# Embedding tower on one core: the gathers' ids loaded first, weight chunks asked for later, fewer dummy multiplications

## The chip, the cores and the metric

One Trainium2 chip, one of its cores. The metric is device time in microseconds (us) of one execution, lower is better; times compared here are medians of several executions.

## What is computed

Of 32 embedding tables one row each is looked up per batch row (512 batch rows, 64 numbers per row). Every pair of the 32 fields (496 pairs) is contracted with its own 64x64 matrix, and the 496 numbers per batch row go through a linear layer and a small network:

```python
e = jnp.stack([tbl_f[ids[:, f]] for f in range(32)], axis=1)     # (512, 32, 64)
rows, cols = np.triu_indices(32, k=1)
pij = jnp.einsum('bpe,dpe,bpd->bp', e[:, rows, :], kernel, e[:, cols, :])
z = pij @ W.T + b                                                # (512, 256)
h = jnp.concatenate([z, dense_ctx], axis=1)
h = jnp.maximum(h @ W_top1 + b_top1, 0.0)
h = jnp.maximum(h @ W_top2 + b_top2, 0.0)
y = h @ W_top3
```

## The kernel before, in words

The batch is worked in two halves of 256 rows, one after the other. Fields go two by two: 16 couples, c = 0 to 15. A couple's rows are brought to emb with four gathers per half (2 fields x 2 blocks of 128 batch rows, L449, one indirect DMA each, issued one after the other by GpSimd, which is POOL in the profile), turned by TensorE (L642) and copied to et by ScalarE (L467). Four fields (couples 0 and 1) of the first half are not gathered: VectorE compares their ids, broadcast to all partitions, with row numbers (L567, eight one-hot blocks), and TensorE multiplies the one-hot blocks with the whole tables (look_up, L623), which SyncE and ScalarE load into tbl.

Each half has 62 steps. A step multiplies one couple with up to four blocks of the pair matrices: a pair step is 8 matmul records at L683, a rows step 4 at L669, a diags step 16 at L676. VectorE multiplies the result with the other couple's embeddings (L551, L534); TensorE sums those products over the partitions (L698), or ScalarE sums them (L482). After each step the semaphore t_ready is raised by one. The order of all work is written out once in PLAN (make_plan), and every engine follows it in order.

The pair matrices come in 16 chunks of 512 KB (kw, eight slots); the two halves load them anew, 32 loads in all, by SyncE at L409. Before chunk k SyncE waits (L423) until t_ready has reached the chunk's first step less CHUNK_LEAD, and at least 1 (L423), and until the slot is free (L426). Behind chunk 11 (MLP_LOAD_CHUNK) SyncE issues nine loads of the later layers' weights (L430): 256 + 256 + 1536 + 512 + 512 KB and four of 1 to 2 KB. All of SyncE's transfers go out in order on one queue (q1). In the first half chunk 11 is first used at step 42, chunk 12 at step 46, chunk 13 at step 47, chunk 14 at step 53; chunk 25 at step 97 and chunk 26 at step 96, both counted over the two halves.

At the start SyncE loads ids_and_rows (128 x 544 bytes: the gathers' ids, and the row numbers that the one-hot compare needs), then tbl of couple 0; ScalarE loads ids_all (the four looked-up fields' ids, broadcast from one row to 128 partitions) and tbl of couple 1. TensorE multiplies the identity with itself 14 times (WARM_UPS, L715), and ahead of the couples 2, 3, 4 and 6 another 6, 6, 4 and 6 times (KEEP_BUSY, L637). One such multiplication of f32 is two matmul records.

```python
if k >= FIRST_CHUNKS:
    sp.wait_ge(t_ready, max(chunk_steps(k)[0] - CHUNK_LEAD, 1))
...
for _ in range(KEEP_BUSY.get(first, 0) if h == 0 else 0):
    nc.tensor.matmul(ps[:, TP, 0:P], ident[:, :], ident[:, :], start=True, stop=True)
for x in range(count):
    c = first + x
    pe.wait_ge(gathered[h][c], 16 * 2 * HBT)
```

Of the kernel before, what the change touches and what calls it, by code (L numbers as in the profile page):

```python
# [7 lines left out]
F32 = mybir.dt.float32  # L8
F32R = mybir.dt.float32r
I32 = mybir.dt.int32  # L10
# [5 lines left out]
P = 128  # L16
BATCH = 512
BT = BATCH // P
HALVES = 2
HB = BATCH // HALVES  # L20
HBT = BT // HALVES
FIELDS = 32
# [11 lines left out]
FIELD_ORDER = LOOKED_UP_FIELDS + tuple(f for f in range(FIELDS) if f not in LOOKED_UP_FIELDS)  # L34
LOOKED_UP = len(LOOKED_UP_FIELDS) // 2
LOOKUP_BLOCKS = 8

QUADS = COUPLES // 4
CHUNKS = 16
CHUNK_COLS = 1024  # L40
CHUNK_SLOTS = 8
FIRST_CHUNKS = 2
CHUNK_LEAD = 16
MLP_LOAD_CHUNK = 11


# [7 lines left out]

DVE_ROWS_AT = ((0, 3, 11, 15), (0, 2, 3, 7, 10, 12, 13, 14, 20, 21))

WARM_UPS = 14

KEEP_BUSY = {2: 6, 3: 6, 4: 4, 6: 6}
T_SLOTS = 3  # L60
SUM_STEPS = 4
SUM_LAG = 3
# [241 lines left out]
    return rows  # L304


def build(nc, ids, ids_t, lookup_tables, tables, k_chunks, w_t, b_pair, w1, w1_dense, b1, w2, b2, w3, dense_t, out):
    with ExitStack() as ctx:
        def sb(name, shape, dt=F32):
            return ctx.enter_context(nc.sbuf_tensor(name, shape, dt))  # L310

        def sem(name):
            return ctx.enter_context(nc.semaphore(name))

        ids_and_rows = sb("ids_and_rows", [P, FIELDS * BT + LOOKUP_BLOCKS], I32)
        emb = sb("emb", [P, BT, FIELDS * D])
        et = sb("et", [P, COUPLES, BATCH])
        kw = sb("kw", [P, CHUNK_SLOTS * CHUNK_COLS])
# [3 lines left out]
        pij = sb("pij", [P, HALVES, W_CHUNKS, HB])  # L322
# [12 lines left out]
        w3_sb = sb("w3_sb", [P, H2M])  # L335
        y_sb = sb("y_sb", [1, BATCH])

        ids_sb = ids_and_rows[:, 0:FIELDS * BT].rearrange("p (f b) -> p f b", b=BT)
        row_of = ids_and_rows[:, FIELDS * BT:].bitcast(F32)


        z = emb[:, 0, 0:ZM * HB].rearrange("p (m b) -> p m b", b=HB)
        h1 = emb[:, 0, ZM * HB:(ZM + H1M) * HB].rearrange("p (m b) -> p m b", b=HB)
# [2 lines left out]

        tbl = emb[:, HBT:BT, :].rearrange("p t (c x) -> p (t c) x", c=2)[:, 0:LOOKED_UP]
        onehot = [prod[:, c, :, :] for c in range(LOOKUP_BLOCKS)]
        ids_all = pij[:, :, :, :].rearrange("p h c b -> p (h c) b")[:, 0:2 * LOOKED_UP, :].bitcast(I32)

        ps = ctx.enter_context(nc.psum_tensor("ps", [P, 8, BATCH], F32))
        ACC, TP = 6, 7
# [9 lines left out]
        ids_loaded = sem("ids_loaded")  # L362
        mlp_loaded = sem("mlp_loaded")
        gathered = [[sem(f"gathered{h}_{c}") for c in range(COUPLES)] for h in range(HALVES)]
        chunk_loaded = [sem(f"chunk_loaded{c}") for c in range(CHUNK_SLOTS)]
        lookup_ids_loaded = sem("lookup_ids_loaded")
        tables_loaded = [sem(f"tables_loaded{c}") for c in range(LOOKED_UP)]
        onehot_ready = sem("onehot_ready")
        looked_up = sem("looked_up")
# [29 lines left out]
        def chunk_steps(k):  # L399

            h, c = divmod(k, CHUNKS)
            own = [i for i, step in enumerate(STEPS[h]) if step[3] // 8 == c]
            return h * N_STEPS + own[0], h * N_STEPS + own[-1]

        @block.sync
        def _(sp):
            def load_chunk(k):
                slot = k % CHUNK_SLOTS
                sp.dma_start(kw[:, slot * CHUNK_COLS:(slot + 1) * CHUNK_COLS],  # L409
                             k_chunks[k % CHUNKS]).then_inc(chunk_loaded[slot], 16)  # L410

            sp.dma_start(ids_and_rows[:, :], ids).then_inc(ids_loaded, 16)
            sp.dma_start(tbl[:, 0], lookup_tables[0]).then_inc(tables_loaded[0], 16)
            mlp_loads = [
                (w1d_raw[:, :], w1_dense), (dense_raw[:, :], dense_t),
                (w_sb[:, :, :, :], w_t), (w1_sb[:, :, :], w1[0:D1, :].rearrange("(o p) m -> p o m", p=P)),
                (w2_sb[:, :, :], w2.rearrange("(k p) m -> p k m", p=P)),
                (bp_sb[:, :], b_pair), (b1_sb[:, :], b1), (b2_sb[:, :], b2), (w3_sb[:, :], w3),
            ]

            for k in range(HALVES * CHUNKS):
                if k >= FIRST_CHUNKS:
                    sp.wait_ge(t_ready, max(chunk_steps(k)[0] - CHUNK_LEAD, 1))  # L423
                if k >= CHUNK_SLOTS:

                    sp.wait_ge(t_ready, chunk_steps(k - CHUNK_SLOTS)[1] + 1)  # L426
                load_chunk(k)
                if k == MLP_LOAD_CHUNK:
                    for load in mlp_loads:
                        sp.dma_start(*load).then_inc(mlp_loaded, 16)  # L430
            sp.wait_ge(y_ready, HALVES)
            sp.dma_start(out.rearrange("b o -> o b"), y_sb[:, :]).then_inc(stored, 16)
            sp.wait_ge(stored, 16)
# [19 lines left out]

        @block.scalar
        def _(act):
            act.dma_start(ids_all.rearrange("p f b -> p (f b)"), ids_t.broadcast_to([P, 2 * LOOKED_UP * HB])
                          ).then_inc(lookup_ids_loaded, 16)
            act.dma_start(tbl[:, 1], lookup_tables[1]).then_inc(tables_loaded[1], 16)
            for item in PLAN:
                kind, h = item[:2]  # L460
# [26 lines left out]
                elif kind == "sums" and fill_end(*item[1:]):  # L487
                    f = (item[3] - 1) // FILL_STEPS
# [28 lines left out]
        def _(dve):  # L517
# [43 lines left out]
            dve.wait_ge(sel_ready, 1)  # L561
            nc.vector.memset(sel[0:D, STRIP - 2:STRIP - 1], 1.0).then_inc(sel_ready, 1)
            nc.vector.memset(sel[D:P, STRIP - 1:STRIP], 1.0).then_inc(sel_ready, 1)
            dve.wait_ge(lookup_ids_loaded, 16)
            dve.wait_ge(ids_loaded, 16)
            for c in range(LOOKUP_BLOCKS):
                nc.vector.tensor_scalar(onehot[c], ids_all.rearrange("p (j f) b -> p j (f b)", j=2),  # L567
                                        row_of[:, c:c + 1], None, ALU.is_equal).then_inc(onehot_ready, 1)
# [2 lines left out]
            for item in PLAN:  # L571
                kind, h = item[:2]
# [27 lines left out]
        def _(pe):  # L600
# [16 lines left out]
            def look_up():  # L617
                for c in range(LOOKUP_BLOCKS):
                    for m in range(LOOKED_UP):
                        pe.wait_ge(onehot_ready, c + 1)  # L620
                        pe.wait_ge(tables_loaded[m], 16)
                        for x in range(2):
                            mm = nc.tensor.matmul(ps[x * D:(x + 1) * D, LOOKUP_BANK[m], 0:HB],  # L623
                                                  tbl[:, m, x * LOOKUP_BLOCKS * D + c * D:
                                                      x * LOOKUP_BLOCKS * D + (c + 1) * D],
                                                  onehot[c][:, m, x * HB:(x + 1) * HB],
                                                  start=(c == 0), stop=(c == LOOKUP_BLOCKS - 1))
                        if c == LOOKUP_BLOCKS - 1:
                            mm.then_inc(looked_up, 1)

            def transpose_couples(h, first, count):
                u = COUPLE_USE[h, first]
                if u:

                    pe.wait_ge(tp_taken, u)
                for _ in range(KEEP_BUSY.get(first, 0) if h == 0 else 0):
                    nc.tensor.matmul(ps[:, TP, 0:P], ident[:, :], ident[:, :], start=True, stop=True)  # L637
# [75 lines left out]
            pe.wait_ge(ident_ready, 1)  # L713
            for _ in range(WARM_UPS):
                nc.tensor.matmul(ps[:, TP, 0:P], ident[:, :], ident[:, :], start=True, stop=True)  # L715
# [108 lines left out]
```

## Time and profile before

| what | us |
|---|---|
| median of 3 runs (234.9 to 236.77) | 236.57 |
| the profiled execution | 236.42 |
| its span, first to last instruction | 234.4 |
| TensorE (PE) busy in the span | 221.6 (95%) |
| VectorE (DVE), ScalarE (ACT), GpSimd (POOL) busy | 173.3, 122.1, 115.2 |

The span leaves out 2.0 us around the instructions. All times in the rows below are us from the span's start. PE's matmuls are pipelined, so its busy share is no measure of its peak; what counts is where it waits.

### The profile page before, as it was taken

To read this page: it belongs to the slowest core of one execution; us is meant where nothing else is said; L and a number is where in the kernel's file an instruction comes from. 1 tells how busy PE (TensorE), PEld (TensorE's weight loads), DVE (VectorE), ACT (ScalarE), POOL (GpSimd) and SP (SyncE) were. 2 spreads that over 40 slices of the span, in tenths; PEclk is the share of its full clock that TensorE was granted. 3 is DMA by queue.
4 is the path that set the end of the run, shared out by engine and by line. 5 is a ranking of instruction groups with operands and counts; after the bars stand their busy time and mean duration, and the time that the engine had idled before them with its cause. 6 is when DMAs were issued, how large, how long until landed. Compare 5 with 4: busy or idle time off the path is not lost.

```text
span 234.4 us, 4616 instructions
## 1 busy us (share of the span) xinstructions
PE 221.6 (95%) x1532; PEld 132.1 (56%) x1532; DVE 173.3 (74%) x160; ACT 122.1 (52%) x880; POOL 115.2 (49%) x126
## 2 busy tenths in 40 slices
PE   7798797999999999999999989999999999999996
PEld 7676555554554555554665446464544746564583
DVE  0902565589999789988898970989999999597020
ACT  2011001004969953997759433949893692785121
POOL 1777777777777777777777777760000000000000
PEclk9999999999999999999999999999999999999999
DMA  5715731433499825444337141333232200000000
GB/s 180 296 29 171 239 113 29 132 107 112 119 303 370 298 69 177 114 120 125 106 66 257 28 120 23 112 122 95 89 108 76 89 0 3 1 0 3 0 0 0
DMA packets 10857, 25.79 MB, mean 110 GB/s; under 512 B 3154, under 2 KB 3794, under 8 KB 10707
## 3 DMA queue, kind: packets, MB, share of 16 engines
q1 hardware_dynamic: 6706, 20.53, 25.4%
q0 software_dynamic: 3840, 3.94, 8.0%
q10 hardware_dynamic: 288, 1.05, 1.4%
q8 instruction: 12, 0.20, 0.3%
q14 instruction: 11, 0.08, 0.1%
HBM read 25.50 MB, written 0.00 MB: 109 GB/s over the span
## 4 chain that ended last, share of the span: by engine, by line
PE 76%; POOL 10%; issue 5%; DMA 4%; DVE 3%; ACT 3%; DVEq 0%
PE ps L683 27%; PE ps L698 15%; PE ps L669 15%; POOL emb L449 10%; PE ps L707 5%; PE ps L676 3%; PE ps L642 3%; PE ps L753 3%; PE ps L763 3%; DMA ids_and_rows<-in_ids 2%; DMA emb<-in_tbl,ids_and_rows 2%; ACT row_prod L482 1%; DVE prod L551 1%; PE ps L771 1%; DVE row_sums L556 1%
## 5 line engine op out<-in xcount | busy, mean ns | idle before, releaser
L449 POOL DMA_INDIRECT emb<-in_tbl,ids_and_rows x120 | 114.5, 954 | 41.0 <-issue 36.3
L551 DVE TENSOR_TENSOR prod<-ps,et 128x1024 f32<-128x1024 f32 x80 | 95.0, 1216 | 33.5 <-PE ps L683 33.3
L482 ACT ACTIVATE row_prod<-row_prod 128x64 f32<-128x64 f32 x416 | 99.4, 244 | 2.5 <-DVE row_prod L534 2.4
L683 PE MATMUL ps<-et,kw 64*128 64x256 f32 x640 | 83.6, 389 | 3.5 <-issue 2.1
L683 PEld LDWEIGHTS ps<-et,kw 64*128 64x128 f32 x640 | 60.2, 186 | 38.4 <-issue 35.3
L482 ACT ACTIVATION_READ_ACCUMULATOR row_prod<-row_prod 128x1 f32 x416 | 79.2, 190 | 0.0
L534 DVE TENSOR_TENSOR row_prod<-ps,emb 128x1024 f32<-128x1024 f32 x40 | 48.6, 1215 | 3.3 <-PE ps L669 3.2
L669 PE MATMUL ps<-kw,et 64*128 64x512 f32 x160 | 42.6, 608 | 0.2 <-DVE prod L551 0.2
L698 PE MATMUL ps<-prod,sel 128*32 128x512 f32 x336 | 41.0, 599 | 0.0
L467 ACT ACTIVATE et<-ps 128x256 f32<-128x256 f32 (+1 forms) x21 | 9.9, 470 | 46.2 <-PE ps L642 46.2
L698 PEld LDWEIGHTS ps<-prod,sel 128*32 128x32 f32 x336 | 8.9, 109 | 22.8 <-issue 14.5
L669 PEld LDWEIGHTS ps<-kw,et 64*128 64x128 f32 x160 | 14.3, 186 | 6.7 <-issue 5.5
L556 DVE TENSOR_REDUCE row_sums<-row_prod 128x16 f32<-128x1024 f32 x14 | 16.7, 1207 | 0.0
L642 PE MATMUL ps<-ident,emb 128*128 128x128 f32 x60 | 11.0, 289 | 3.3 <-DMA emb<-in_tbl,ids_and_rows 1.6
L707 PE MATMUL ps<-pij,w_sb 128*128 128x256 f32 (+2 forms) x48 | 12.5, 399 | 0.1
L546 DVE TENSOR_TENSOR prod<-ps,et 64x1024 f32<-64x1024 f32 x8 | 9.8, 1222 | 3.1 <-PE ps L676 3.1
L642 PEld LDWEIGHTS ps<-ident,emb 128*128 128x128 f32 x60 | 6.3, 141 | 9.9 <-issue 6.1
L707 PEld LDWEIGHTS ps<-pij,w_sb 128*128 128x128 f32 (+2 forms) x48 | 8.3, 188 | 5.0 <-issue 3.5
L567 DVE TENSOR_SCALAR prod<-pij,ids_and_rows 128x1024 f32<-128x1024 int32 x8 | 5.5, 760 | 4.9 <-DMA ids_and_rows<-in_ids 4.9
L505 ACT ACTIVATE emb<-ps,b_sb 128x256 f32<-128x256 f32 x6 | 2.8, 473 | 12.0 <-PE ps L753 12.0
L490 ACT ACTIVATE pij<-ps 128x512 f32<-128x512 f32 x4 | 2.4, 597 | 11.8 <-PE ps L698 11.8
L623 PE MATMUL ps<-prod,emb 128*64 128x256 f32 x64 | 7.1, 380 | 1.4 <-DMA emb<-in_lookup_tables 1.4
(39 smaller groups left out, 87.1 us busy)
## 6 DMA issues: line engine op xcount, KB each, us to landing
kw<-in_k_chunks SPq DMA_DIRECT2D x32, 512.0 KB, 3.5
emb<-in_tbl,ids_and_rows POOLq DMA_INDIRECT x120, 2.5
w_sb<-in_w_t SPq DMA_DIRECT2D x1, 1536.0 KB
w_sb<-in_w SPq DMA_DIRECT2D x2, 512.0 KB
pij<-in_ids_t ACTq DMA_DIRECT2D x1, 512.0 KB, 5.0
emb<-in_lookup_tables ACTq DMA_DIRECT2D x1, 512.0 KB, 7.2
emb<-in_lookup_tables SPq DMA_DIRECT2D x1, 512.0 KB, 7.3
w1d_raw<-in_w_dense SPq DMA_DIRECT2D x1, 256.0 KB
```

The source lines that it names most:

```text
L449: pool.indirect_dma_start(emb[:, bt, (2 * c + x) * D:(2 * c + x + 1) * D], None, tables[f], bass.IndirectOffsetOnAxis(ids_sb[:, f, bt:bt + ...
L467: nc.scalar.activation(et[:, item[2]:item[2] + item[3], cols(h)], ps[:, TP, 0:item[3] * HB].rearrange("p (c b) -> p c b", b=HB), ACT.Copy) ...
L482: last = nc.scalar.activation(pairs, pairs, ACT.Copy, accum_out=row_sums[:, h * HBT + STEPS[h][i][4], row:row + 1])
L534: nc.vector.tensor_tensor(row_prod[:, r % ROW_SLOTS, :, :], t, e, ALU.mult).then_inc(prod_ready, 1)
L546: last = nc.vector.tensor_tensor(to[own], t[own], e, ALU.mult)
L551: nc.vector.tensor_tensor(to, t, e, ALU.mult).then_inc(prod_ready, 1)
L556: nc.vector.tensor_reduce(row_sums[:, h * HBT + STEPS[h][i][4], at:at + 16], row_prod[:, slot, :, :].rearrange("p j (x d) -> p (j x) d", d=D),
L642: last = nc.tensor.transpose(ps[:, TP, x * HB + b * P:x * HB + (b + 1) * P], emb[:, h * HBT + b, 2 * c * D:2 * (c + 1) * D], ident[:, :])
L669: last = nc.tensor.matmul(t[:, jj, :], et[own, n, tile], kw[own, own_at * P:(own_at + 4) * P], start=True, stop=True)
L683: last = nc.tensor.matmul(t[:, jj, x * HB:(x + 1) * HB], kw[own, (own_at + x) * P:(own_at + x + 1) * P], et[own, n, cols(h)], start=True, ...
L698: last = nc.tensor.matmul(ps[STRIP * (x % 4):STRIP * (x % 4 + 1), ACC, :], sel[:, STRIP - 2 - 2 * at:2 * STRIP - 2 - 2 * at], prod[:, PROD ...
L707: mm = nc.tensor.matmul(banks("z_early", h)[:, m, 0:HB], w_sb[0:rows, h, c, m * P:(m + 1) * P], pij[0:rows, h, c, :], start=(first and (c, ...
```

## The change

The load of the gathers' ids holds nothing but them (128 x 512 bytes) and stays first on SyncE's queue. The looked-up ids and the row numbers come as one array lookup_in, already repeated for every partition (128 runs of 5120 bytes), second on SyncE's queue, ahead of tbl of couple 0. ScalarE no longer loads ids; it waits for the gathers' ids before it issues its only load, tbl of couple 1. VectorE waits for lookup_in alone. CHUNK_LEAD goes from 16 to 6, WARM_UPS from 14 to 9, and the dummies ahead of couples are 5, 3 and 4 for the couples 3, 4 and 5.

```diff
-CHUNK_LEAD = 16
+CHUNK_LEAD = 6
-WARM_UPS = 14
-KEEP_BUSY = {2: 6, 3: 6, 4: 4, 6: 6}
+WARM_UPS = 9
+KEEP_BUSY = {3: 5, 4: 3, 5: 4}
...
-        ids_and_rows = sb("ids_and_rows", [P, FIELDS * BT + LOOKUP_BLOCKS], I32)
+        ids_sb = sb("ids_sb", [P, FIELDS, BT], I32)
...
-        ids_all = pij[:, :, :, :].rearrange("p h c b -> p (h c) b")[:, 0:2 * LOOKED_UP, :].bitcast(I32)
+        lookup_sb = pij[:, :, :, :].rearrange("p h c b -> p (h c b)")[:, 0:LOOKUP_COLS].bitcast(I32)
+        ids_all = lookup_sb[:, 0:2 * LOOKED_UP * HB].rearrange("p (f b) -> p f b", b=HB)
+        row_of = lookup_sb[:, 2 * LOOKED_UP * HB:2 * LOOKED_UP * HB + LOOKUP_BLOCKS].bitcast(F32)
...
-            sp.dma_start(ids_and_rows[:, :], ids).then_inc(ids_loaded, 16)
+            sp.dma_start(ids_sb[:, :, :], ids).then_inc(ids_loaded, 16)
+            sp.dma_start(lookup_sb, lookup_in).then_inc(lookup_in_loaded, 16)
             sp.dma_start(tbl[:, 0], lookup_tables[0]).then_inc(tables_loaded[0], 16)
...
-            act.dma_start(ids_all.rearrange("p f b -> p (f b)"), ids_t.broadcast_to([P, 2 * LOOKED_UP * HB])
-                          ).then_inc(lookup_ids_loaded, 16)
+            act.wait_ge(ids_loaded, 16)
             act.dma_start(tbl[:, 1], lookup_tables[1]).then_inc(tables_loaded[1], 16)
...
-            dve.wait_ge(lookup_ids_loaded, 16)
-            dve.wait_ge(ids_loaded, 16)
+            dve.wait_ge(lookup_in_loaded, 16)
```

## Rows read from the trace of the kernel before

**Rows 1.** The chain of work that ended last, by line (page).

```profile
PE ps L683 27%; PE ps L698 15%; PE ps L669 15%; POOL emb L449 10%; PE ps L707 5%; PE ps L676 3%; PE ps L642 3%; PE ps L753 3%; PE ps L763 3%; DMA ids_and_rows<-in_ids 2%; DMA emb<-in_tbl,ids_and_rows 2%; ACT row_prod L482 1%; DVE prod L551 1%; PE ps L771 1%; DVE row_sums L556 1%
```

**Rows 2.** The front of that chain in order of time: start, us, what.

```profile
0.74 5.20 DMA ids_and_rows<-in_ids
6.22 1.55 POOL emb L449
...
35.74 3.79 DMA emb<-in_tbl,ids_and_rows
```

**Rows 3.** Timeline to 40 us: start, us, engine, operation, count, idle before.

```profile
1.52 5.74 PE L715 MATMUL ps<-ident 128*128 128x128 f32 x28 [1.52 <-POOL ident L439]
...
8.68 7.13 PE L623 MATMUL ps<-prod,emb 128*64 128x256 f32 x64 [1.43 <-DMA emb<-in_lookup_tables]
...
9.37 1.02 POOL L449 DMA_INDIRECT emb<-in_tbl,ids_and_rows  x1 [0.30 <-issue]
...
16.28 1.60 PE L637 MATMUL ps<-ident 128*128 128x128 f32 x12 [0.47 <-ACT et L463]
...
19.51 0.94 POOL L449 DMA_INDIRECT emb<-in_tbl,ids_and_rows  x1 [0.30 <-issue]
...
26.32 0.44 PE L642 MATMUL ps<-ident,emb 128*128 128x128 f32 x2 [1.10 <-DMA emb<-in_tbl,ids_and_rows]
...
39.67 0.41 PE L642 MATMUL ps<-ident,emb 128*128 128x128 f32 x2 [0.52 <-DMA emb<-in_tbl,ids_and_rows]
```

**Rows 4.** DMA issues: KB each, median us from issue to landing (page).

```profile
kw<-in_k_chunks SPq DMA_DIRECT2D x32, 512.0 KB, 3.5
emb<-in_tbl,ids_and_rows POOLq DMA_INDIRECT x120, 2.5
...
emb<-in_lookup_tables SPq DMA_DIRECT2D x1, 512.0 KB, 7.3
```

**Rows 5.** Windows: PE, PEld, DVE, ACT, POOL busy, PEclk, DMA share, GB/s.

```profile
1.50:7.30 5.80, 5.74 (x28) 5.54 (x28) 1.26 (x2) 1.28 (x1) 1.08 (x1) 1.00 0.85 286
7.30:8.70 1.40, 0.02 (x2) 0.05 (x2) 1.40 (x3) 0.00 (x0) 1.09 (x2) 1.00 1.03 421
...
70.00:72.00 2.00, 2.00 (x14) 0.86 (x12) 2.00 (x3) 2.00 (x19) 1.39 (x3) 1.00 0.95 395
...
64.50:80.00 15.50, 15.50 (x114) 8.19 (x113) 14.03 (x14) 13.10 (x105) 11.84 (x13) 1.00 0.97 332
```

**Rows 6.** The chain in order of time, steps 35 and 36, then 45 and 46.

```profile
77.34 0.86 PE ps L669 x4
78.20 0.86 PE ps L683 x8
...
89.34 1.93 PE ps L683 x16
```

**Rows 7.** Timeline of SyncE: first of the nine loads, then chunk 12 and later.

```profile
63.95 0.42 SPq L430 DMA_DIRECT2D w1d_raw<-in_w_dense  x1
...
71.59 109.74 SPq L409 DMA_DIRECT2D kw<-in_k_chunks  x20
```

**Rows 8.** Line L409 in short windows: chunk 11; chunk 13; chunks 21 and 22.

```profile
L409 SPq DMA_DIRECT2D kw<-in_k_chunks x1: 328/328/328, 63.6 to 63.6; - x1
...
L409 SPq DMA_DIRECT2D kw<-in_k_chunks x1: 384/384/384, 72.2 to 72.2; - x1
...
DMA to landing us min/median/max: 9.2/9.2/9.2
...
L409 SPq DMA_DIRECT2D kw<-in_k_chunks x2: 328/356/383, 121.0 to 121.4; - x2
...
DMA to landing us min/median/max: 4.0/4.5/4.9
```

**Rows 9.** Line L715, by lines, in the windows 1.5 to 6.1 and 6.6 to 8.6.

```profile
L715 PE MATMUL ps<-ident 128*128 128x128 f32 x21 | 4.8, 429 | 1.5 <-POOL ident L439 1.5
...
L715 PE MATMUL ps<-ident 128*128 128x128 f32 x6 | 0.9, 283 | 0.0
```

More of the change, by code:

```diff
@@ L36 @@
 LOOKUP_BLOCKS = 8
+LOOKUP_COLS = (2 * LOOKED_UP + 1) * HB
 QUADS = COUPLES // 4
@@ L304, in slot_pairs, with build @@
     return rows
-def build(nc, ids, ids_t, lookup_tables, tables, k_chunks, w_t, b_pair, w1, w1_dense, b1, w2, b2, w3, dense_t, out):
+def build(nc, ids, lookup_in, lookup_tables, tables, k_chunks, w_t, b_pair, w1, w1_dense, b1, w2, b2, w3, dense_t, out):
     with ExitStack() as ctx:
@@ L336, in build @@
         y_sb = sb("y_sb", [1, BATCH])
-        ids_sb = ids_and_rows[:, 0:FIELDS * BT].rearrange("p (f b) -> p f b", b=BT)
-        row_of = ids_and_rows[:, FIELDS * BT:].bitcast(F32)
         z = emb[:, 0, 0:ZM * HB].rearrange("p (m b) -> p m b", b=HB)
@@ L365, in build @@
         chunk_loaded = [sem(f"chunk_loaded{c}") for c in range(CHUNK_SLOTS)]
-        lookup_ids_loaded = sem("lookup_ids_loaded")
+        lookup_in_loaded = sem("lookup_in_loaded")
         tables_loaded = [sem(f"tables_loaded{c}") for c in range(LOOKED_UP)]
@@ L785 @@
     w = w[:, _np.array([slot_pairs(h) for h in range(HALVES)])]
-    rows = _np.arange(P * LOOKUP_BLOCKS, dtype=_np.float32).reshape(P, LOOKUP_BLOCKS)
+    lookup_ids = a["ids"][:HB, list(FIELD_ORDER[:2 * LOOKED_UP])].T.reshape(1, -1)
+    rows = _np.zeros((P, HB), _np.float32)
+    rows[:, :LOOKUP_BLOCKS] = _np.arange(P * LOOKUP_BLOCKS).reshape(P, LOOKUP_BLOCKS)
     def table_blocks(t):
@@ L795 @@
     arrays = {
-        "ids_t": a["ids"][:HB, list(FIELD_ORDER[:2 * LOOKED_UP])].T.reshape(1, -1),
+        "lookup_in": _np.concatenate([_np.tile(lookup_ids, (P, 1)), rows.view(_np.int32)], axis=1),
         "lookup_tables": _np.stack([_np.concatenate([table_blocks(a[f"tbl_{f}"]) for f in fields_of(c)], axis=1)
                                     for c in range(LOOKED_UP)]),
-        "ids": _np.concatenate([a["ids"].reshape(BT, P, FIELDS).transpose(1, 2, 0).reshape(P, -1), rows.view(_np.int32)],
-                               axis=1),
+        "ids": a["ids"].reshape(BT, P, FIELDS).transpose(1, 2, 0),
         "k_chunks": chunk_weights(k),
```

## The prediction

> **What bounds the kernel now.** I read the page's chain by line first: five sixths of it are TensorE lines, and the only other large entry is GpSimd's gather line, L449, at 10% [rows 1]. The chain in order of time shows where that stands: everything ahead of 39.5 us. The ids land at 5.94 us (0.74 + 5.20), the first gather starts at 6.22, the gathers go on without a hole until the one issued at 35.74 lands at 39.53 [rows 2], and couple 7's transposes start at 39.67 [rows 3]. That is the 24th gather, and 23 paces fill 29.5 us, so a pace is 1.28 us: most are 0.94 of work and 0.30 of issue [rows 3]. From 39.67 on TensorE passes the chain on almost alone. So there are two stages: in front the stream of gathers decides, provided TensorE is ready for each couple; behind it TensorE, provided the chunks are there. The change touches both. I then read the timeline of the front, the windows of DMA traffic, and SyncE's queue.
>
> **The gathers start earlier.** The ids are 64 KB now, first on an idle queue, with no 512 KB load on the other queue beside them. The trace has no such load alone. Bounds: it can't be slower than today's 5.20 us [rows 2], and it takes some time above zero. The nearest row is a chunk: 3.5 us for 512 KB [rows 4], of which 1.25 us is transfer at 421 GB/s [rows 5], so 2.25 us is fixed; 64 KB more make 2.4 to 2.5. I take 2.5: landing at 3.25, first gather 0.28 later at 3.5 instead of 6.22, 2.7 us earlier. The start-up traffic now lies beside more gathers; the first one took 1.55 and the third 1.02 instead of 0.94 [rows 2, 3], so I add 0.2. The 24th gather is then issued at 33.2 and lands 2.5 us later if it is the median one [rows 4], 3.8 if it is as late as today [rows 2]: at 35.7 or 37.0. The transposes, now at 39.67, come 2.5 to 3.8 us earlier. I take 3.2.
>
> **TensorE must be ready by then.** Today it waits only 0.52 us for couple 7 and 1.10 us for couple 4 [rows 3], so an earlier stream alone would be worth half a microsecond; the dummies have to go too. They are 22 today (44 records, 1.60 us per 12 [rows 3]) and 12 afterwards (24 records): 20 records at 0.133 are 2.7 us. Couple 4's wait of 1.1 us goes as well, since the chunks that the lead of 16 asks for around the first steps no longer stand beside its gathers; even if they did, it would come 2.7 us earlier with the stream. So TensorE reaches couple 7 at 39.15 - 2.7 - 1.1 = 35.3, with the look-up where it is.
>
> The look-up starts when the tables land, 1.21 + 7.3 = 8.5 us [rows 4]; its 7.13 us follow at TensorE's pace [rows 3]. Afterwards 1.73 MB must land instead of 1.60 (64 + 640 + 512 + 512 KB). At 421 GB/s from 2.0 us on that is 6.1 us, plus half a microsecond; at 286 GB/s it is 8.5 [rows 5]. I take 8.0, half a microsecond earlier than today. VectorE's one-hot blocks no longer wait for two loads that interleave, and stay ahead of TensorE either way. So TensorE arrives at about 34.8, before the gathers' 35.7 to 37.0, and the gathers still decide. Five fewer warm-ups cost nothing in time, as TensorE stands waiting for the tables anyway. What they cover is the clock: in the first 4.8 us records are 429 ns long, behind that 283 [rows 9], 1.2 against 2.4 GHz, and nine warm-ups end at about 5.6 us, before the rise. Should the look-up begin at the lower level, it is longer by half of 4.8 us, 2.4, TensorE arrives at 37.2, and the front's gain is 2.5. With that the front gives 2.5 to 3.8 us, and 3.2 stays.
>
> **Chunks asked for six steps ahead.** From step 35 at 77.34 to step 46 at 90.2 are 11 steps, 1.17 us each [rows 6]: six steps are 7.0 us, against 3.5 us for a chunk to land [rows 4], so most chunks come in time. Chunks 25 and 26 go out as a pair, and 26 has five steps, 5.9 us; such a pair lands in 4.9 us [rows 8] plus the 0.4 us between the issues. That just fits.
>
> One place does not fit. The nine loads of 3.1 MB still hang behind chunk 11, and chunk 12 stands behind them on the same queue. Today chunk 11 goes out at 63.6 us [rows 8], and chunk 13 lands at 72.2 + 9.2 = 81.4 [rows 8]. Two chunks issued together land 0.4 + 4.9 - 4.0 = 1.3 us apart [rows 8], so chunk 12 lands at about 80.1, 16.5 us behind chunk 11's issue. Step 46, its first user, starts at 90.2 (the second of two steps in the 1.93 us from 89.34 [rows 6]): a cover of 10 us, which the lead of 16 bought. With a lead of 6 chunk 11 goes out when t_ready is 36, at the end of step 35, 78.2 us on the old scale [rows 6]. SyncE needs 8 us to issue the nine loads (63.95 to 71.59 [rows 7]), past the point where t_ready reaches 40, so the wait of chunk 12 no longer matters and the queue runs as today: 78.2 + 16.5 = 94.7 for chunk 12, while TensorE wants it at 90.2. TensorE stands for 4.5 us, with all the rest of its order behind the wait: VectorE, ScalarE and the later chunks all follow TensorE's steps. Chunk 13 lands at 96.0, before step 47, which now starts at about 97.5.
>
> Bounds: DMA is 97% busy in this stretch at 332 GB/s [rows 5], so it is bandwidth that is late. At the best window, 395 GB/s [rows 5], 4.2 MB of loads and 0.4 MB of gathers take 11.6 us, with 2.25 fixed 13.9: a wait of 1.9. The other end is chunk 13's 17.8 us: 5.8. I take 4.5, the row of this very queue. Nothing behind gives it back: from 90 us on TensorE is the chain with short waits that follow its own results.
>
> **Sum**, on the profiled execution: 236.4 - 3.2 + 4.5 = 237.7 us. That execution lies 0.15 us under the median of the runs, so it stands for them.
>
> **Rivals.**
>
> 1. The wait costs the clock too. An idle 4.5 us in the middle has no counterpart in the trace; the granted clock is 1.00 in all the windows read, where TensorE is seldom idle over 1.4 us [rows 5]. For it: the start shows that TensorE begins at the lower level after idleness and worked 4.8 us before it rose [rows 9]. The price is half of such a stretch, 2.4 us: 240.1. It decides "slower" once more than 1.2 us are lost this way. Against it: one gap may be too little. The Trainium skill, "TensorE: Matmul & The Clock Gate", section "Why this matters for your kernels", says that an idle gap between bursts of matmuls sends the clock back to its lower rate; by that rule this rival is the forecast, and no row here tests it.
>
> 2. The block of loads passes in time, because with chunk 11 asked for late nothing else is on the queue: the wait is 1.9 us or less and the front's gain stays: 236.4 - 3.2 + 1.9 = 235.1, and 233.2 with no wait at all; 234.2 between them. Against it: today's queue was as empty, and 97% busy. The Trainium skill, "DMA: Bandwidth & Descriptors", Specifications, gives a fabric ceiling of 435 GB/s; an estimate from it is 9.7 us for 4.2 MB, which with the fixed part would end about when the chunk is wanted. The measured 332 GB/s speaks against it.
>
> 3. The front doesn't move: the ids gain little because the 640 KB of lookup_in follow on the same queue, or TensorE is late at couple 7. Then the gathers end at most 1 us earlier and the wait at step 46 stands: 236.4 - 1.0 + 4.5 = 239.9. For it: today's ids landed within 0.2 us of a 512 KB load issued with them. Against it: a queue that works in order has the ids out first.
>
> **Chances.** The forecast 0.45, with its own range 236.4 to 238.9 (front 2.5 to 3.8, wait 4 to 5, the rest for the clock); rival 1 0.27; rival 2 0.15; rival 3 0.08; 0.05 for what I don't see. A measurement of this kernel can tell about 1% from no change, that is 234.2 to 238.8 us counts as the same. Below lies half of rival 2 and little else: 0.10. Above lie most of rivals 1 and 3 and the forecast's upper end: 0.33. The rest, 0.57, is within. The range 233.8 to 240.6 takes in rival 1 with some more of the clock, rival 3, and rival 2 down to a wait of 0.6 us.
>
> **What would show it.** Right: the ids land near 3.3 us and the first gather starts near 3.5; couple 7's transposes near 36.5; chunk 12's record shows some 16 us from chunk 11's issue, and TensorE's longest idle time, about 4.5 us, ends by a DMA of kw ahead of the step 46 matmuls. Rival 1: matmul records behind that gap are longer for some us than the same ones elsewhere. Rival 2: no such gap. Wrong altogether: first gather still at 6 us, or a look-up well over 7.13 us that makes TensorE late for several couples.

## The result and the profile after

| | before | changed |
|---|---|---|
| median, us | 235.83 (4 runs) | 242.24 (240.72 to 242.8, 4 runs) |
| profiled execution, us | 236.42 | 240.72 |
| its span, us | 234.4 | 238.6 |

The changed kernel is slower: ratio 1.0266, 95% interval 1.0222 to 1.031. Forecast were 237.7 us and a range to 240.6. On the medians the loss is 6.4 us. The profiled execution is the fastest of the four (mean granted clock 0.993, the others 0.979 to 0.986), and its trace shows 4.3 us of the loss (240.72 less 236.42); the other 2.1 us are in no trace.

The two traces, step by step (0 to 123, over both halves), differ by three amounts. Steps 10 to 45 start 0.85 us earlier than before (step 10 at 39.74 for 40.59). Step 46 starts 2.52 us later. Steps 47 to 123 start 4.26 us later, all of them. So the front gave 0.85, TensorE lost 3.37 ahead of step 46, and 1.74 between step 46 and step 47. From step 10 on nothing else moved.

The front, from the timeline of the changed kernel (start, us, engine, line, operation, count, idle before):

```profile
0.74 0.41 SPq L413 DMA_DIRECT2D ids_sb<-in_ids  x1
...
1.52 4.21 PE L716 MATMUL ps<-ident 128*128 128x128 f32 x18 [1.52 <-POOL ident L441]
...
2.71 0.37 ACTq L460 DMA_DIRECT2D emb<-in_lookup_tables  x1
2.96 1.10 POOL L451 DMA_INDIRECT emb<-in_tbl,ids_sb  x1 [1.49 <-DMA ids_sb<-in_ids]
...
6.59 1.12 PE L624 MATMUL ps<-prod,emb 128*64 128x256 f32 x4 [0.87 <-DVE prod L568]
...
10.51 8.62 PE L624 MATMUL ps<-prod,emb 128*64 128x256 f32 x60 [2.79 <-DVE prod L568]
...
38.78 0.44 PE L643 MATMUL ps<-ident,emb 128*128 128x128 f32 x2
```

The gathers start at 2.96 instead of 6.22 [rows 2], 3.26 us earlier. But couple 7's transposes start at 38.78 with no idle time before them: TensorE is late, not the gathers. The look-up, one piece of 7.13 us before [rows 3], is cut in two. Its records come in groups of four, in turn for couple 0 and couple 1. The first four need the tables of couple 0; the next four need those of couple 1, so that all the other sixty stand behind that wait. It is put down to VectorE (L568), whose first block, the only one needed there, had long been done; what ended it is a DMA, by the page's list of issues (KB, median us to landing):

```profile
emb<-in_lookup_tables SPq DMA_DIRECT2D x1, 512.0 KB, 4.8
emb<-in_lookup_tables ACTq DMA_DIRECT2D x1, 512.0 KB, 7.7
```

ScalarE's load, issued at 2.71, lands at 10.4 (before it went out at 1.16 and took 7.2, to 8.4). In the trace's DMA packets none of it moves before 6.5 us; from there its 0.5 MB take 3.5 us, beside 0.7 MB on SyncE's queue. The second part of the look-up then takes 8.62 us, because TensorE starts it at the lower clock. The same line in two windows, 10.4 to 14.2 and 14.6 to 19.2 us (count | busy us, mean ns of one):

```profile
L624 PE MATMUL ps<-prod,emb 128*64 128x256 f32 x18 | 4.1, 637 | 2.8 <-DVE prod L568 2.8
```

```profile
L624 PE MATMUL ps<-prod,emb 128*64 128x256 f32 x42 | 4.8, 381 | 0.0
```

Eighteen records in 4.1 us are 0.23 us each, 42 in 4.8 are 0.11: 1.2 GHz, then 2.4. The clock column of the windows (PEclk, third from the end) does not show it, as the first change on record in this trace comes at 14.45 us:

```profile
10.50:14.40 3.90, 3.90 (x19) 2.49 (x21) 0.00 (x1) 0.00 (x0) 2.99 (x4) 1.00 0.17 38
```

Now the second place, TensorE's timeline from 88 us:

```profile
88.42 1.14 PE L684 MATMUL ps<-et,kw 64*128 64x256 f32 x8
92.76 1.94 PE L684 MATMUL ps<-et,kw 64*128 64x256 f32 x8 [3.21 <-DMA kw<-in_k_chunks]
94.63 2.76 PE L699 MATMUL ps<-prod,sel 128*32 128x512 f32 x16
97.32 1.13 PE L670 MATMUL ps<-kw,et 64*128 64x512 f32 x4
```

Step 46 stands for 3.21 us until a chunk lands. Then its eight records take 1.94 us and the sixteen of the sums 2.76, where 1.14 and 1.92 are usual. In the kernel before the same two steps and the sums run on without a wait:

```profile
89.27 2.00 PE L683 MATMUL ps<-et,kw 64*128 64x256 f32 x16
91.20 1.92 PE L698 MATMUL ps<-prod,sel 128*32 128x512 f32 x16
```

SyncE's timeline, two lines of the chain in order of time (chunk 11's issue, chunk 12's way to landing) and the windows (PE, PEld, DVE, ACT, POOL busy, PEclk, DMA share, GB/s) show why:

```profile
77.77 0.43 SPq L432 DMA_DIRECT2D w1d_raw<-in_w_dense  x1
...
85.25 114.28 SPq L410 DMA_DIRECT2D kw<-in_k_chunks  x20
```

```profile
77.39 0.33 SPq L410
...
85.25 7.47 DMA kw<-in_k_chunks
```

```profile
92.70:97.40 4.70, 4.64 (x26) 1.68 (x26) 2.35 (x2) 0.00 (x0) 3.48 (x5) 0.64 0.53 166
...
78.00:93.00 15.00, 11.79 (x84) 6.46 (x84) 12.30 (x11) 8.14 (x65) 11.34 (x13) 1.00 1.00 337
```

Chunk 11 goes out at 77.4, the nine loads from 77.77, chunk 12 at 85.25, and it lands 7.5 us later at 92.7. DMA is busy throughout at 337 GB/s. Behind the wait, from 92.7 to 97.4 us, the granted clock is 0.64 on average.

### The profile page after: what moved, and what is told of

It reads as the page before. It is cut to its first block, busy times and chain, and to the rows that moved or that the text cites. A ratio compares the mean times of both kernels' runs of the same rounds, so it can differ in the third digit from the quotient of the medians.

```text
span 238.6 us, 4556 instructions
## 1 busy us (share of the span) xinstructions
PE 222.1 (93%) x1502; PEld 129.1 (54%) x1502; DVE 173.3 (73%) x160; ACT 122.1 (51%) x880; POOL 114.5 (48%) x126
## 4 chain that ended last, share of the span: by engine, by line
PE 82%; DMA 5%; DVE 4%; SPq 3%; ACT 3%; issue 2%
PE ps L684 29%; PE ps L699 15%; PE ps L670 13%; PE ps L708 5%; PE ps L624 4%; PE ps L643 4%; PE ps L677 3%; DMA kw<-in_k_chunks 3%; SPq L432 3%; PE ps L754 3%; PE ps L764 3%; DVE prod L568 2%; DMA pij<-in_lookup_in 2%; PE ps L638 1%; ACT row_prod L484 1%
## 5 line engine op out<-in xcount | busy, mean ns | idle before, releaser
L451 POOL DMA_INDIRECT emb<-in_tbl,ids_sb x120 | 113.8, 948 | 37.8 <-issue 36.3
L684 PE MATMUL ps<-et,kw 64*128 64x256 f32 x640 | 84.7, 392 | 6.7 <-DMA kw<-in_k_chunks 3.2
L699 PE MATMUL ps<-prod,sel 128*32 128x512 f32 x336 | 41.8, 609 | 0.0
L624 PE MATMUL ps<-prod,emb 128*64 128x256 f32 x64 | 9.7, 470 | 3.7 <-DVE prod L568 3.7
L624 PEld LDWEIGHTS ps<-prod,emb 128*64 128x64 f32 x64 | 6.0, 170 | 7.3 <-DVE prod L568 3.6
## 6 DMA issues: line engine op xcount, KB each, us to landing
w_sb<-in_w SPq DMA_DIRECT2D x2, 512.0 KB, 10.4
```

What stands on the lines that cost most here:

```text
L451: pool.indirect_dma_start(emb[:, bt, (2 * c + x) * D:(2 * c + x + 1) * D], None, tables[f], bass.IndirectOffsetOnAxis(ids_sb[:, f, bt:bt + ...
L684: last = nc.tensor.matmul(t[:, jj, x * HB:(x + 1) * HB], kw[own, (own_at + x) * P:(own_at + x + 1) * P], et[own, n, cols(h)], start=True, ...
L699: last = nc.tensor.matmul(ps[STRIP * (x % 4):STRIP * (x % 4 + 1), ACC, :], sel[:, STRIP - 2 - 2 * at:2 * STRIP - 2 - 2 * at], prod[:, PROD ...
```

## The experiments

Each kernel is the changed one with the edit shown; ratios are to the kernel before, timed beside it, and "profiled" is one execution. The first four take up one cause each.

**Lead of 16 again.**

```diff
-CHUNK_LEAD = 6
+CHUNK_LEAD = 16
```

> The changed kernel with the lead of 16 steps back, all else as changed. Theory (two costs at step 46: a wait of 3.2 us for chunk 12 behind the nine weight loads, and 1.7 us of matmuls at the lower clock behind that wait): both go, no idle time of TensorE ends by a DMA of kw, steps 47 and later come 5.0 us earlier than in the changed kernel, profiled time near 235.7 us; the median keeps what the front loses, about 236 to 237. Rival (the front's look-up at the lower clock is what costs in most executions): the median falls by less than 3 us.

Median 236.08, ratio 1.0001 (0.9966 to 1.0035), profiled 236.18. In TensorE's timeline the wait and the slow records are gone:

```profile
88.87 2.00 PE L684 MATMUL ps<-et,kw 64*128 64x256 f32 x16
90.80 1.92 PE L699 MATMUL ps<-prod,sel 128*32 128x512 f32 x16
92.66 1.13 PE L670 MATMUL ps<-kw,et 64*128 64x512 f32 x4
```

With this one constant back, nothing of the loss is left; the rest of the change comes out at nothing, within 0.35%, since couple 7 still starts at 39.23.

**Fourteen warm-ups again.**

```diff
-WARM_UPS = 9
+WARM_UPS = 14
```

> The changed kernel with 14 warm-ups instead of 9. Theory (the look-up is long because the clock had not risen when it started): the look-up's second part starts at 10.5 us at the higher clock, ends near 17.2 instead of 19.1, couple 7's transposes come 1.9 us earlier, profiled time near 238.8 us. Rival (the tables of couple 1 land at 10.4 us, and in the idle time before that the clock falls again or never rises): the look-up still begins at the lower clock at 10.5, the gain is under 0.5 us.

Ratio 1.028 (1.0207 to 1.0353), profiled 240.69: no gain, the rival held. TensorE's timeline, and the windows 5.2 to 11.9 and 11.9 to 15.4 us:

```profile
1.52 5.11 PE L716 MATMUL ps<-ident 128*128 128x128 f32 x28 [1.52 <-POOL ident L441]
7.01 0.65 PE L624 MATMUL ps<-prod,emb 128*64 128x256 f32 x4 [0.39 <-DMA emb<-in_lookup_tables]
10.78 8.38 PE L624 MATMUL ps<-prod,emb 128*64 128x256 f32 x60 [3.12 <-DVE prod L568]
```

```profile
5.20:11.90 6.70, 3.20 (x28) 2.40 (x29) 5.39 (x8) 0.00 (x0) 5.18 (x6) 1.00 0.77 294
11.90:15.40 3.50, 3.50 (x20) 2.52 (x18) 0.00 (x0) 0.00 (x0) 2.59 (x4) 0.51 0.10 23
```

Here the clock had risen during the warm-ups: the first four look-up records take 0.65 us, not 1.12. It fell at 11.9 us, with the look-up already running again, after a stretch in which TensorE had worked 3.20 of 6.70 us.

**Tables of couple 1 on SyncE's queue, ahead of the chunks.**

```diff
-            sp.dma_start(tbl[:, 0], lookup_tables[0]).then_inc(tables_loaded[0], 16)
+            for m in range(LOOKED_UP):
+                sp.dma_start(tbl[:, m], lookup_tables[m]).then_inc(tables_loaded[m], 16)
...
-            act.wait_ge(ids_loaded, 16)
-            act.dma_start(tbl[:, 1], lookup_tables[1]).then_inc(tables_loaded[1], 16)
```

> The changed kernel with the tables of couple 1 loaded by SyncE right behind those of couple 0 and ahead of the first chunk, ScalarE loads nothing and waits for no ids. Theory (the tables of couple 1 are late because they are issued after the ids have landed and then share the engines with two chunks): they land near 7.8 us, the look-up has no wait inside, ends near 16, couple 7's transposes come some 3 us earlier than in the changed kernel, profiled time near 237.6 us. Rival (the lower clock is all of it): the look-up starts at 6.6 us but runs at the lower clock throughout, 13 us, and the gain is under 1 us.

Ratio 1.0136 (1.0078 to 1.0194), profiled 238.18. The wait inside the look-up shrinks from 2.79 to 0.62 us and couple 7 starts 2.4 us earlier, where 3 and a profiled 237.6 were expected. The second part of the look-up still takes 8.23 us, 1.5 more than the 6.70 of a run below at the higher clock, so the clock is the smaller part of the front's loss. The edit changes the queue and the moment of issue together and does not tell them apart.

```profile
7.20 0.65 PE L623 MATMUL ps<-prod,emb 128*64 128x256 f32 x4 [1.86 <-DMA emb<-in_lookup_tables]
8.48 8.23 PE L623 MATMUL ps<-prod,emb 128*64 128x256 f32 x60 [0.62 <-DMA emb<-in_lookup_tables]
...
36.37 0.44 PE L642 MATMUL ps<-ident,emb 128*128 128x128 f32 x2
```

**Dummies in the wait.**

```diff
-                pe.wait_ge(chunk_loaded[k % CHUNK_SLOTS], 16 * (k // CHUNK_SLOTS + 1))
                 pe.wait_ge(tp_taken, COUPLE_USE[h, n] + 1)
+                if (h, i) == (0, 46):
+                    for _ in range(13):
+                        nc.tensor.matmul(ps[:, TP, 0:P], ident[:, :], ident[:, :], start=True, stop=True)
+                pe.wait_ge(chunk_loaded[k % CHUNK_SLOTS], 16 * (k // CHUNK_SLOTS + 1))
```

> The changed kernel with 13 multiplications of the identity with itself (26 records, 2.9 us) just ahead of step 46's wait for chunk 12. Theory (1.7 us of the loss are the clock, which falls because TensorE stands idle for 3.2 us): the wait for chunk 12 ends at the same time, but step 46 and the sums behind it take 1.0 and 1.9 us as elsewhere; profiled time about 1.7 us lower, 239.0. Rival (step 46 and the sums are slow for another reason, as the weight loads that land then): they stay at 1.9 and 2.7 us and the time is unchanged.

Ratio 1.0167 (1.0104 to 1.0231), profiled 238.65. The step still waits for its chunk, but it and the sums have their usual length, 1.13 and 1.92 us: it was the clock, not the loads that land beside them. Of the 2.1 us by which this execution is shorter than the changed kernel's, 1.6 arise here and 0.5 ahead of it.

```profile
88.79 3.17 PE L664 MATMUL ps<-ident 128*128 128x128 f32 x26
92.29 1.13 PE L687 MATMUL ps<-et,kw 64*128 64x256 f32 x8 [0.33 <-DMA kw<-in_k_chunks]
93.35 1.92 PE L702 MATMUL ps<-prod,sel 128*32 128x512 f32 x16
```

**Is it the lead or the block?**

```diff
-MLP_LOAD_CHUNK = 11
+MLP_LOAD_CHUNK = 13
```

> The changed kernel, lead of 6 kept, with the nine weight loads issued behind chunk 13 instead of chunk 11. Theory (it is the block in front of chunk 12 that makes the lead of 6 too short, not the lead by itself): chunk 13 goes out near 84 us, chunk 14 lands 15.3 us later, near 99.5, and step 53 wants it near 99.8, so TensorE waits under 1 us anywhere; the time is that of the lead of 16, median 236.1. Rival (six steps are too few for the chunks in general, or the block only moves the wait): a wait of over 2 us at step 53 or at another chunk, median above 238.5.

Median 236.46, ratio 1.0044 (1.0016 to 1.0072), profiled 236.02. With the lead of 6 kept, step 46 runs through and step 53 waits 0.33 us:

```profile
100.31 1.13 PE L684 MATMUL ps<-et,kw 64*128 64x256 f32 x8 [0.33 <-DMA kw<-in_k_chunks]
```

So six steps are enough for the chunks that have nothing in front of them: no other step waits for one. Chunk 14 now has the same 3.1 MB in front of it, and lands 16.0 us behind chunk 13's issue at 84.3. It is nearly in time because its user, step 53, comes 12 steps behind that issue, where step 46 came ten behind chunk 11's. What matters is the lead together with the place of the block.

**The front, further.** Lead of 16, tables on SyncE's queue, nine warm-ups; then the same with 14.

> The lead of 16 and the tables of couple 1 behind those of couple 0 on SyncE's queue; nine warm-ups. Theory (the two costs are in different stages and add up): couple 7's transposes near 36.4 as with the tables alone, no wait at step 46, so 5.0 us under that kernel: profiled 233.2, median near 233.6, ratio to the kernel before 0.99. Rival (with the lead of 16 three chunks are asked for at the first step's end, the gathers beside them land late and take the gain back): couple 7's transposes after 38 us, median above 235.

> The same with 14 warm-ups. Theory (with the tables at 8.3 us the clock's level in the look-up is what is left between TensorE and the gathers): 14 warm-ups leave less idle time ahead of the look-up, it takes 7.1 us more often, ends near 15.7 instead of 16.7, and couple 7's transposes come near 35.3, where its last gather lands: about 1 us less than with nine warm-ups, median near 232.6. Rival (the clock falls in the idle time between warm-ups and look-up all the same, as it did with 14 warm-ups in the changed kernel): no difference from nine.

Nine warm-ups: ratio 0.9905 (0.9869 to 0.9941), profiled 232.67. Fourteen: 0.9894 (0.9817 to 0.997), profiled 232.46. The two edits add up as expected (233.2 profiled for nine). The ratios of nine and fourteen are not told apart, their intervals overlap; in the profiles fourteen warm-ups bring couple 7 from 35.95 to 34.86 and the look-up's second part from 7.58 us to the full-clock 6.70:

```profile
8.46 6.70 PE L623 MATMUL ps<-prod,emb 128*64 128x256 f32 x60 [1.18 <-DVE prod L567]
...
34.86 0.44 PE L642 MATMUL ps<-ident,emb 128*128 128x128 f32 x2
...
69.00 0.44 PE L642 MATMUL ps<-ident,emb 128*128 128x128 f32 x2 [0.64 <-DVE row_prod L535]
```

Of these 1.1 us only 0.2 are left at the end. The last row says where they went: at 69.0 couple 13 is late. The profile names VectorE, but that wait is for four gathers, the last of which, issued at 62.1 beside the nine loads, took 6.9 us to land (2.5 is the median):

```profile
L452 POOL DMA_INDIRECT emb<-in_tbl,ids_sb x1: 944/944/944, 62.1 to 62.1; - x1
...
  PEld ps L642: 0.9, 1
...
DMA to landing us min/median/max: 6.9/6.9/6.9
```

**Lead of 6, loads behind chunk 13, tables on SyncE's queue, 20 warm-ups.**

> Lead of 6, the nine loads behind chunk 13, the tables of couple 1 on SyncE's queue, 20 warm-ups. Theory: no wait at step 46 or 53, TensorE busy until the tables land at 8.3 us and the look-up at the higher clock, couple 7's transposes at 34.9, where the gathers bind: profiled near 232, median near 232.2, the fastest of these kernels. Rival (20 warm-ups at the lower clock run beyond 8.3 us and delay the look-up, or what the lead of 6 saves in the front is nothing): as slow as the lead of 16 with 14 warm-ups, or slower.

Ratio 0.9871 (0.9821 to 0.9922), median 232.93, profiled 234.1, the slowest of its four executions, instead of 232. In the profile the rival held: 20 warm-ups run to 9.1 us and delay the look-up, and step 53 waits 1.31 us for chunk 14. By the interval it is no faster than the one with 14.

**The tables at once, without the wait for the ids** (lead of 16).

```diff
-            act.wait_ge(ids_loaded, 16)
```

> The changed kernel with the lead of 16, and ScalarE issues the tables of couple 1 at once instead of waiting for the ids. Theory (the wait buys the early ids and costs the look-up, as the tables then land behind two chunks): without it the ids land later, between 3.5 and 5.2 us, the tables of couple 1 by 8 us, the look-up has no long wait inside and ends near 16; couple 7's transposes come at 36 to 37.5 instead of 39.2, median near 234 against 236.1 with the wait. Rival (the queue of chunks and tables is what is slow, whoever issues when): tables of couple 1 still land after 9.5 us, the gain is under 0.5 us.

Ratio 0.9943 (0.9894 to 0.9993), profiled 235.73. The early part came out: ids at 4.8 us instead of 2.7, tables of couple 1 at 4.6 and of couple 0 at 7.6, look-up of 7.13 us ending at 14.8. The end did not: couple 7 starts at 38.75, hardly earlier. Couple 4's gathers, two microseconds later now and beside the chunks that the lead of 16 asks for, took up to 5.2 us to land and kept TensorE waiting, and the granted clock was 0.51 from 26.9 to 30.4 us:

```profile
24.82 0.44 PE L642 MATMUL ps<-ident,emb 128*128 128x128 f32 x2 [2.44 <-DMA emb<-in_tbl,ids_sb]
25.78 2.71 PE L683 MATMUL ps<-et,kw 64*128 64x256 f32 x16 [0.52 <-issue]
```

**The old dummies in the best front** (lead of 16, tables on SyncE's queue, 14 warm-ups).

```diff
-KEEP_BUSY = {3: 5, 4: 3, 5: 4}
+KEEP_BUSY = {2: 6, 3: 6, 4: 4, 6: 6}
```

> The fastest front (lead of 16, tables of couple 1 on SyncE's queue, 14 warm-ups) with the dummies ahead of the couples as before: 6, 6, 4 and 6. Theory (TensorE sets the front once the gathers are early, so each dummy counts): 20 records more at 0.11 us and two starts of a run, 2.5 us; couple 7's transposes near 37.3 instead of 34.9, profiled near 234.9. Rival (the dummies keep the clock up, or fill time in which TensorE waits for gathers): within 0.5 us of the same kernel with fewer dummies.

Profiled 233.62, couple 7 at 36.81: the dummies taken out are worth 1.95 us there, 2.5 expected, and 1.2 at the end. Its ratio, 0.987 (0.9823 to 0.9917), is against other runs of the kernel before (median 236.57, not 235.48) and can't be told from the 0.9894 of the kernel with fewer dummies, so by the ratios the gain is not shown.

**The fastest front a second time, and with the loads behind chunk 13.**

> The lead of 16, tables of couple 1 on SyncE's queue, 14 warm-ups, a second time. Theory: as the first time, a ratio of 0.985 to 0.992 to the kernel before, faster than before by about 1%; at step 33 TensorE waits 0.6 us for the last gather of couple 13, which lands 6.9 us after its issue. Rival: the first ratio came from a few lucky executions, the interval holds 1.

> The same with the nine loads behind chunk 13. Theory (with an earlier front the gathers of couple 13 are late a second time, because they are issued beside the nine loads): two chunks later the loads no longer stand beside them, they land after about 2.5 us, the wait at step 33 goes, 0.85 us less, profiled near 231.6; chunk 14 still lands more than 5 us ahead of step 53. Rival (the wait is VectorE's, as the profile puts it): it stays, no difference.

Side by side: 0.9897 (0.987 to 0.9924) and 0.9885 (0.9859 to 0.9912); profiled 232.39 and 231.73. In the repeat the wait is 0.27 us, less than expected, and here the profile names the gathers:

```profile
69.16 0.44 PE L642 MATMUL ps<-ident,emb 128*128 128x128 f32 x2 [0.27 <-DMA emb<-in_tbl,ids_sb]
```

With the loads two chunks later couple 13's transposes follow those of couple 12 without a gap:

```profile
67.99 0.66 PE L642 MATMUL ps<-ident,emb 128*128 128x128 f32 x4
```

So that wait was the gathers' beside the nine loads. From there on the steps start 0.8 us earlier than in the first profile of the kernel with 14 warm-ups, and 0.95 earlier than in the repeat, of which 0.46 came in the front. By the ratios the gain is not shown; the intervals overlap. Both are faster than the kernel before by about 1%.

## Why the prediction was wrong

- **Ids first.** Right. Landing 2.5 us after issue was taken, 1.9 came; the gathers start 3.26 us earlier, 2.7 was said, and the 24th goes out at 32.19, 33.2 was said.
- **"TensorE must be ready by then."** This step failed, in the term for the start of the look-up: "I take 8.0", with the look-up then running 7.13 us. It started at 6.59, stood from its fifth record on until 10.51 and ended at 19.1; TensorE reached couple 7 at 38.78, not at 34.8. Both tables were counted as one amount of bytes. But those of couple 1 are issued 1.5 us later than before, while SyncE's queue holds two chunks more than the sum of 1.73 MB counts; they landed at 10.4. The Trainium skill, "DMA: Bandwidth & Descriptors", section "Queues, rings and completion order", says that each DMA engine takes turns between the queues that have work for it. The trace agrees for the second part of the load's 7.7 us: from 6.5 us on it moved 0.5 MB beside 0.7 MB of SyncE's queue. What held back its first packet for 3.8 us stays open; issued at 0.74 us, in the run without the wait for the ids, it was 1.0.
- **Warm-ups "cost nothing in time".** Sized too small. The lower clock in the look-up was priced, at 2.4 us, for a front of 2.5, and 3.2 was kept all the same. With the late tables it came on top of them. Taking the front in its two parts: tables 2.4 us (38.78 to 36.37), clock 1.1 (35.95 to 34.86). Together they are most of the 3.9 us between the changed kernel and the one with both undone; the 0.4 between 36.37 and 35.95, where the edit differs only in the lead, are a look-up of 8.23 or 7.58 us. With both undone couple 7 starts at 34.86, 4.8 us earlier than before, where the changed kernel gained 0.85 and 3.2 was forecast. That with the tables late the clock falls again even behind 14 warm-ups was not seen.
- **Chunk 12.** The mechanism was right, at the place and in the order given. Its size was 3.2 us, not 4.5: chunk 12 landed 15.3 us after chunk 11's issue, not 16.5. That was luck: it hid 1.3 us of the miss.
- **The clock behind the wait.** This step failed too: the sum has no term for it. The forecast had the clock hold; rival 1, at 0.27, had it fall and priced that at 2.4 us. It fell and cost 1.7 us; 26 dummy records in the wait kept it up. The rule of the Trainium skill cited for rival 1 ("TensorE: Matmul & The Clock Gate", section "Why this matters for your kernels") agrees with the trace: 0.64 behind a gap of 3.2 us.
- **Sum.** -0.85 + 3.4 + 1.7 is the +4.3 of the profiled execution; -3.2 + 4.5 was forecast. On the medians the loss is 2.1 us more: 0.6 because the profiled execution before lies that much above its median, and 1.5 because the changed kernel's lies below its own. The other executions show a lower mean clock (0.979 to 0.986 against 0.993), but the profiled one with 14 warm-ups has 0.986 at 240.69 us, so the mean does not place the 1.5 us. Where they are lost stays open.
- **Rival 2**, the block passing in time with a wait of 1.9 us or less, is out: 3.2 us, at 337 GB/s in that stretch. **Rival 3**, a front that hardly moves, happened through its second branch, TensorE late; as a whole it had 0.08. It and rival 1 were taken as alternatives; they came together, and the range had no room for both.

## What to carry to other kernels

A lead counted in steps that covers a load alone (3.5 us here) need not cover what stands ahead of it (15.3 us for chunk 12); before shortening it, look for the one place where a large block stands in front of a load on the same queue. A load put behind a wait does not keep its place: issued 1.5 us later, the tables landed 2 us later, on a queue of their own. Issued at once on that queue they landed at 4.6 us, but the ids at 4.8 instead of 2.7; fourth on SyncE's queue they landed at 8.3 to 8.5, with the ids first. In the profiles the second order is the faster one (232.67 against 235.73 us, lead of 16, nine warm-ups); the intervals of the two ratios overlap. Price a wait of TensorE with the slower matmuls behind it, not only with its own length.

## What the runs showed of the hardware

- Behind a wait of 3.2 us (chunk 12) the granted clock fell, and 26 matmul records in the wait kept it up. In the changed kernel with 14 warm-ups the eight records behind that wait still took 1.14 us, and it was the sums behind them that were slow, 3.60 us instead of 1.92. The clock fell behind a wait of 2.44 us for gathers as well (the run without the wait for the ids); no run takes that wait away alone, so its part is not shown.
- PEclk reads 1.00 in windows ahead of the first change on record, where 18 records in 4.1 us show the lower level; there the length of a record is the better witness.
- A load of 512 KB issued on ScalarE's queue at 2.71 us, after and beside 2.2 MB on SyncE's, had its first packet at 6.5 us and landed at 10.4. Issued at 0.74 us it had its first packet 1.0 us later and landed at 4.6.
- Gathers of 32 KB, 2.5 us as a rule, take up to 6.9 us while 3.1 MB stand on SyncE's queue.
